# Four LSTM states in float16 parts, with the high part cast by GpSimd

**Profile.** How to read it: one execution, slowest core, us unless ns; L and a number is a source line. 1 busy time by engine, 2 the same in 40 slices (tenths; PEclk the granted TensorE clock), 3 DMA queues, 4 the chain that set the end, 5 groups by cost and what they waited for, 6 DMA issues and landing times.

```text
span 227.7 us, 5165 instructions; the slowest of 8 cores (226.0 to 227.7 us)
## 1 busy us (share of the span) xinstructions
PE 213.6 (94%) x1359; PEld 132.6 (58%) x1359; DVE 183.8 (81%) x422; ACT 180.5 (79%) x322; POOL 64.4 (28%) x84
## 2 busy tenths in 40 slices
PE   6899999999999999999999999999999999999950
PEld 6866666666654344444444487775454767888720
DVE  1479999999999879999999585569886856857783
ACT  3399999999995999999999665278977777787543
POOL 2485767767681100000000069300000000000232
PEclk9999999999999999999999999999999999999995
DMA  4999754500081000000000000000000000000013
GB/s 119 247 295 312 204 151 86 181 4 0 1 273 55 0 1 0 0 1 3 0 0 0 0 1 4 0 3 1 0 0 4 0 3 1 0 4 0 0 50 138
DMA packets 6795, 12.21 MB, mean 54 GB/s; under 512 B 880, under 2 KB 2032, under 8 KB 6640
## 3 DMA queue, kind: packets, MB, share of 16 engines
q1 hardware_dynamic: 6480, 11.56, 17.4%
q10 hardware_dynamic: 288, 0.33, 0.4%
HBM read 10.83 MB, written 1.05 MB: 52 GB/s over the span
## 4 chain that ended last, share of the span: by engine, by line
PE 82%; DVE 6%; issue 4%; ACT 3%; POOL 2%; DMA 1%; DVEq 0%; ACTq 0%; POOLq 0%
PE ps L790 12%; PE ps L951 9%; PE ps L755 5%; PE ps L752 5%; PE ps L753 5%; PE ps L919 5%; PE ps L910 4%; PE ps L911 4%; PE ps L737 3%; PE ps L738 3%; PE ps L739 3%; PE ps L813 2%; PE ps L812 2%; PE ps L817 2%; PE ps L848 2%
## 5 line engine op out<-in xcount | busy, mean ns | idle before, releaser
L1153 ACT ACTIVATE store<-ps,gate_bias 128x256 f32<-128x256 f32 (+2 forms) x78 | 40.1, 563 | 8.6 <-PE ps L919 3.9
L1047 ACT ACTIVATE store<-ps 128x512 f32<-128x512 f32 x64 | 36.6, 599 | 2.8 <-PE ps L755 1.7
L1293 DVE BATCH_NORM_STATS2 chan_st<-store 128x6 f32<-128x512 f32 x58 | 37.4, 679 | 0.6 <-ACT store L1047 0.3
L1084 ACT ACTIVATE store<-store,bn_shift,bn_scale 128x1024 f32<-128x1024 f32 (+1 forms) x33 | 36.5, 1182 | 0.9 <-DVE bn_shift L1278 0.9
L790 PE MATMUL ps<-store,w_rows 128*128 128x512 f32 x64 | 30.3, 596 | 0.6 <-ACT store L1084 0.3
L652 POOL TENSOR_TENSOR ln_rstd<-ln_var,minus_half 128x4 f32<-128x4 f32 x7 | 7.2, 1023 | 78.1 <-DVE ln_minus_mean L1400 78.0
L911 PE MATMUL ps<-store,lstm 128*128 128x256 f16 (+5 forms) x102 | 24.9, 283 | 0.0
L910 PE MATMUL ps<-store,lstm 128*128 128x256 f16 (+5 forms) x102 | 24.6, 283 | 0.0
L951 PE MATMUL ps<-store,lstm_rows 128*128 128x256 f32 (+2 forms) x80 | 24.0, 443 | 0.0
L737 PE MATMUL ps<-ahat,half_ring 128*128 128x128 f16 x128 | 23.6, 222 | 0.1
L739 PE MATMUL ps<-ahat,half_ring 128*128 128x128 f16 x128 | 23.6, 222 | 0.0
(11 more groups left out here) (172 smaller groups left out, 469.9 us busy)
## 6 DMA issues: line engine op xcount, KB each, us to landing
x_ring<-x_nbd SPq DMA_DIRECT2D x14, 256.0 KB, 7.9
lstm_rows<-x_nbd SPq DMA_DIRECT2D x14, 256.0 KB, 6.3
rows<-x_nbd SPq DMA_DIRECT2D x4, 256.0 KB, 7.2
lstm_rows<-wih_t SPq DMA_DIRECT2D x1, 1024.0 KB, 7.7
lstm_rows<-whh_t SPq DMA_DIRECT2D x1, 768.0 KB, 9.2
out<-rows SPq DMA_DIRECT2D x2, 256.0 KB, 2.1
w_rows<-w_t SPq DMA_DIRECT2D x2, 128.0 KB, 7.1
out<-rows SPq DMA_DIRECT2D x2, 128.0 KB, 2.5
```

The costliest lines, as they stand in the source:

```text
L1047: nc.scalar.activation(store[:, h, c * BANK:(c + 1) * BANK], ps[:, product_bank(c, h), :], ACT.Copy)\
L1084: nc.scalar.activation(hidden, hidden, ACT.Relu, bias=bn_shift[:, h:h + 1], scale=bn_scale[:, h:h + 1])\
L1153: nc.scalar.activation(unit_act(n, gate), ps[:, u.banks[j], 0:u.cols], ACT.Tanh if gate == G else ACT.Sigmoid, bias=gate_bias[:, row:row + ...
L1293: nc.vector.bn_stats(chan_st[:, h, c, :], stored).then_inc(chan_stats, 1)
```

**Old kernel.**

| | before |
|---|---|
| median of 3 runs | 228.76 us (228.17 to 229.59) |
| the profiled execution: time, span of its slowest core | 229.48 us, 227.7 us |
| TensorE (PE) busy | 213.6 us, 94% of the span |
| VectorE (DVE) busy | 183.8 us, 81% |
| ScalarE (ACT) busy | 180.5 us, 79% |
| GpSimd (POOL) busy | 64.4 us, 28% |
| PE's share of the chain that ended last | 82% |

**Task.**

```python
def step(carry, x_t):
    h, c = carry
    g = x_t @ Wih.T + h @ Whh.T + bias
    i, f, gg, o = jnp.split(g, 4, axis=-1)
    c = jax.nn.sigmoid(f) * c + jax.nn.sigmoid(i) * jnp.tanh(gg)
    h = jax.nn.sigmoid(o) * jnp.tanh(c)
    return ((h, c), None)
...
for p in range(1, MAX_SKIP + 1):
    nw = Tv // p
    wins = h[:, :nw * p, :].reshape(Bv * nw, p, Hd)
    last = _lstm_last(Wih[p - 1], Whh[p - 1], bih[p - 1], bhh[p - 1], wins)
    idx = jnp.arange(nw) * p + (p - 1)
    h = h.at[:, idx, :].set(last.reshape(Bv, nw, Hd))
...
x = _layernorm(x + _L1_gnn_ref(...), axis=-1)
```

**Change tried.** The states of units 3 and 6 (period 2) and 9 and 10 (period 3) leave FLOAT32_STATES. VectorE still writes each as float32. GpSimd then casts it to its float16 high part, one section at a time (units 3, 6 and 10 have two, unit 9 one). VectorE subtracts for the low part, in the place that LOW_BEHIND_SUM gives. The consumers' 16 gates run three float16 passes each instead of a float32 product. The recurrent weights of period 2 are split into parts too: one more ScalarE copy and one more GpSimd subtraction of 128x512.

```diff
-SPLIT_JOBS = [job for job in LSTM_JOBS if job != PERIODS]
+SPLIT_JOBS = LSTM_JOBS
...
-FLOAT32_STATES = (3, 6, 9, 10, 12, 13, 16, 17, 18, 20)
-CAST_HIGH = ()
+FLOAT32_STATES = (12, 13, 16, 17, 18, 20)
+HIGH_BY_POOL = (3, 6, 9, 10)
...
-LOW_BEHIND_SUM, LOW_BEHIND_HIGH, LOW_BEHIND_LOW = {}, {3: 2}, {}
+LOW_BEHIND_SUM, LOW_BEHIND_HIGH, LOW_BEHIND_LOW = {4: 3, 7: 6, 10: 9, 11: 10}, {3: 2}, {}
...
         def wait_high(eng, n):
-            eng.wait_ge(hi_done, SECTIONS0[n + 1])
+            if n in HIGH_BY_POOL:
+                eng.wait_ge(hi_by_pool, POOL_SECTIONS0[n + 1])
+            else:
+                eng.wait_ge(hi_done, HIGH_SECTIONS0[n + 1])
...
+            for n in HIGH_BY_POOL:
+                u = UNITS[n]
+                for s, windows in enumerate(u.sections()):
+                    pool.wait_ge(hid_done, STATES0[n] + s + 1)
+                    nc.gpsimd.tensor_copy(unit_output(u, 0)[:, windows, :], by_window(unit_state(n), u)[:, windows, :])\
+                        .then_inc(hi_by_pool, 1)
...
-                if job in SPLIT_JOBS:
-                    nc.scalar.activation(lstm16[:, 0, job, :], rows_, ACT.Copy, scale=W_SCALE).then_inc(lstm_hi_done, 1)
+                nc.scalar.activation(lstm16[:, 0, job, :], rows_, ACT.Copy, scale=W_SCALE).then_inc(lstm_hi_done, 1)
...
-                if n in CAST_HIGH:
-                    hidden_state(n)
-                    return cast_high(n)
+                if n in HIGH_BY_POOL:
+                    return hidden_state(n)
```

More of the change, by code:

```diff
@@ L266 @@
 GATE0 = [sum(len(u.gates) for u in UNITS[:n]) for n in range(len(UNITS) + 1)]
-STATES0 = [sum((len(u.sections()) if m in CAST_HIGH else 1) if u.by_parts else 0 for m, u in enumerate(UNITS[:n]))
+STATES0 = [sum((len(u.sections()) if m in HIGH_BY_POOL else 1) if u.by_parts else 0 for m, u in enumerate(UNITS[:n]))
            for n in range(len(UNITS) + 1)]
@@ L270 @@
 SECTIONS0 = [sum(len(u.sections()) for u in UNITS[:n]) for n in range(len(UNITS) + 1)]
+HIGH_SECTIONS0 = [sum(len(u.sections()) for m, u in enumerate(UNITS[:n]) if m not in HIGH_BY_POOL)
+                  for n in range(len(UNITS) + 1)]
+POOL_SECTIONS0 = [total - by_dve for total, by_dve in zip(SECTIONS0, HIGH_SECTIONS0)]
 LATER_SECTIONS0 = [sum(len(u.sections()) for u in UNITS[:n] if not u.first) for n in range(len(UNITS) + 1)]
@@ L465, in build_program @@
                              "hid_done", "hi_done", "lo_done"))
+        hi_by_pool = sem("hi_by_pool")
         h_turned, out_written = sem("h_turned"), sem("out_written")
@@ L1475, in hidden_state @@
                     nc.vector.tensor_tensor(hid, o, th, ALU.mult).then_inc(hid_done if u.by_parts else hi_done, 1)
[L1477 to L1483, removed]
             def hidden_high(n):
```

**Outcome.** The edit cost 1.6% of the run time.

| | before | after |
|---|---|---|
| median (range) | 228.90 us (228.17 to 229.59, 4 runs) | 232.49 us (231.99 to 232.78, 4 runs) |
| ratio to before, 95% interval | 1 | 1.0158 (1.0139 to 1.0178) |
| the profiled execution: time, span of its slowest core | 229.48 us, 227.7 us | 232.42 us, 230.6 us |
| DVE, ACT, POOL busy | 183.8, 180.5, 64.4 us | 185.2, 180.3, 68.5 us |

The account below looks back on a forecast made before the run. TensorE was taken to bound 172.9 to 196.0 us, the gate chain 162.4 to 172.9. Terms 1.0 + 0.2 - 0.4 - 0.3 gave 0.5 us slower, perhaps partly won back: no change, 228.8 us, 80% range 227.1 to 230.5.

Parts of the forecast that it names:

- PE's saving: Units 5 and 8 free 0.86 us of TensorE each, units 11 and 12 0.56 each: 2.8 us in all.
- a loss of 1.0 us by late gates: At unit 5 all eight high passes run first, so its last gate ends about 0.9 us later; about 1.0 us lost.
- 0.2 by the cast: At unit 5, GpSimd's cast by halves ends 0.1 to 0.3 us behind PE's old start at 162.40; nothing at unit 8.
- In the full stretch the later gates give back about half: From 172.9 to 196.0 us, with PE always busy, 0.4 us stays won at unit 8, 0.3 at units 11 and 12 together.
- The other side: Four casts hold PE 0.7 us each and late gates cancel PE's saving: 2.9 us more, about 231.6; slower by over 1%: 0.12.

**Why the prediction was wrong.**

The forecast was no change, 228.8 us with a range up to 230.5; the kernel took 232.49 us, 3.6 us more than before.

**The main cause.** The changed kernel starts the gates of the changed steps later, counted from the state that they need: 1.5 us later at unit 5 (period 2, first stream), 0.9 at unit 8 (period 2, second stream), 2.0 at unit 11 (period 3, first stream). Each way from the one state to the next of its stream grew by that less 0.2 to 0.4 us. The original kernel, with its float32 products and only the announcement of the gates held back on four steps, took 232.22 us against 229.52, 1.17% more, without any cast or added work. The ways there grew by 3.03 us, against 3.71 in the changed kernel. The lateness has three parts. The new form runs the high passes of all four gates first; interleaving low passes with high ones shortened the way by 1.19 us of 3.71. The input passes of three gates of the following unit slid between the high and the low passes of unit 11; putting them back in front won 0.88 us. The high passes wait for the cast; having VectorE write the high part, without GpSimd, won 0.67 us. Apart from these three, the low part of unit 10 was placed behind the next cell sum and cost PE 0.81 us of waiting; moving it won 0.6 us. Input passes, low part and interleaving were added one on another and together won 2.70 us of way, with every cast and subtraction kept; the 0.67 us stand apart and do not add to them. With these three measures the kernel took 229.77 us, still 0.5% above before.

TensorE's clock is no rival cause: it fell on one core of the changed kernel only, core 4, and that core's span of 230.5 us is not the longest. The ways above are from a core that kept its clock.

**PE's saving: right in size, worth almost nothing.** The forecast was 2.8 us less work on TensorE. The passes take the time forecast: the eight high passes and four low ones of unit 5 take 1.73 + 1.03 us against 3.60 for the float32 products. But the time goes into waits: 5.8 us of them between 155 and 200 us, against 0.7 before. Only between units 8 and 9 does the way get shorter, by 0.29 us, and that is not the saving: with the float32 products kept and only the gates announced late the same way was shorter by 0.30 us. A shorter way that may come from the saving shows from unit 11 to 12 alone, and only once unit 10's low part is early: 2.94 us against 3.16 before.

**Unit 5: the sum came true, its terms did not.** Forecast was a loss of 1.0 us by late gates and 0.2 by the cast; the way from unit 3's to unit 5's state grew by 1.22 us. That the two agree is in part luck. The start behind the cast, put 0.1 to 0.3 us behind the old one, was 0.67 us late: from the state's start to the first pass it took 1.97 us (161.74 - 159.77) against 1.30 (162.40 - 161.10). The order of the passes cost less than forecast: from the first pass to VectorE's product with the third gate it took 4.18 us (165.92 - 161.74) against 3.63 (166.03 - 162.40), 0.55 us more, and 0.67 + 0.55 make the 1.22. The forecast's own figures give about this: four float32 gates and one activation take 4 x 0.86 + 0.69 = 4.13 us, the new form 1.9 + 4 x 0.69 = 4.66, so the last gate ends 0.5 us later and not 0.9. The cast was priced by calm ones; two halves took 1.26 us here, and 0.81 us for unit 6's state. The Trainium skill, "GPSIMD Engine Reference", Specifications, says that GpSimd shares its SBUF interfaces with VectorE, with contention where a VectorE instruction has two SBUF inputs. The trace agrees: beside the slow casts the two-input subtraction of 128x512 took 0.88 us instead of 0.69, and the two products of 128x256 together 0.94 instead of 0.76.

**The step that failed: "In the full stretch the later gates give back about half".** From unit 6 on the forecast let PE, busy for all of 23.10 us, keep half of what it saved: 0.4 us won at unit 8 and 0.3 at units 11 and 12. Measured were 0.26 us lost from unit 6 to 9 (0.55 - 0.29) and 2.16 us lost from 9 to 12 (1.78 + 0.38). So 0.7 us to be won became 2.4 us lost, nearly all of the miss. Two errors lie in it. First, a full engine was taken for one that has work in reserve. PE takes its products in the written order, and behind a late low part nothing can step in. The Trainium skill, "TensorE: Matmul & The Clock Gate", Step-by-step: what each phase is for, says that matmuls stay in program order and only weight loads are pulled ahead; the trace agrees, with 1.88 us of waiting at 168.10 while the products of the next group follow at once behind it. The kernel before was balanced, with the gate chain as tight as PE: gates announced late on the untouched kernel cost 1.18 us between units 6 and 8 and 0.96 between 9 and 11, inside the stretch where PE had not been idle at all. Second, the order on PE was read for the products alone. The branch for a state in parts calls the helper for the next unit's input at another place than the float32 branch, and the low parts had been given new places. The forecast counted neither for units 11 and 12, where 1.5 of the 3.7 us came from (0.88 + 0.6).

**The other side.** The forecast named a slower outcome of about 231.6 us with four casts that each hold PE for 0.7 us, less 0.9 us for which it gives no working. The size was near, the reason was not: PE waited for casts twice, 1.5 us in all, and without GpSimd the kernel still took 231.57 and 232.08 us. What is left open: with the three measures together the way is still 1.01 us longer than before, 0.82 of it between units 3 and 5. There the first pass still starts 1.97 us behind the state instead of 1.30, which is 0.67 of the 0.82, and the low part behind the cast still comes late; no kernel joined the high parts by VectorE with the interleaving, so their joint gain is not known.

**What to carry to other kernels.**

When a product is split into parts, look at when its first result is released, not only at the sum of its passes: a form with a quarter less work that releases four results at its end can lose to one that releases them one by one, where the consumer needs 0.6 us for each (here four gates in 2.42 us). An engine that is busy 100% with a fixed order need not be a reserve, and here it was none; in a balanced kernel, price a late result at nearly its full lateness at every step. And when a branch changes, list what else it orders: work placed between two calls may have been the filler of a wait.

**What the runs showed of the hardware.**

The times from state to state repeat within 0.02 us over the eight cores, before and after alike but for one way on one core, while the kernel times of one program spread by 0.4 to 1.4 us and the kernel before differed by 0.8 us between two chips (228.70 and 229.52 us). Differences of a few tenths can so be read from one trace where the time needs many runs.

A GpSimd cast beside VectorE instructions with two inputs slows both: 1.26 against 0.81 us for two halves of 128x256 on GpSimd, 0.88 against 0.69 us for a 128x512 subtraction on VectorE.

A wait of 1.88 us on TensorE, with the engine busy in front of it, was followed by a fall of the granted clock to 0.50 for about 3.4 us on one of eight cores of the changed kernel (also on two cores of one variant and one of another), and by no fall on the others. It cost that core 1.23 us. Where PE waited 0.49 us (before) or 1.67 us (gates announced late) no core showed it.

A float32 product of 128x512 takes PE 0.86 us in a row of them, four times the 0.215 us of a float16 pass of the same size.
